# GroupNorm and attention on 16 images: GpSimd keeps sums and maxima over partitions, VectorE takes the rest

## The chip, the cores and the metric

One Trainium2 chip, of which one core runs the whole program. The time is the device time of one execution in microseconds (us), the median of three runs.

## The reference

x is (16, 512, 32, 32) in float32: 16 images ("batches" here) of C = 512 channels and N = 1024 positions. For each:

```
h    = group_norm(x, 32 groups) * gn_w + gn_b        # mean and variance over 16 channels x 1024 positions
qkv  = einsum('bchw,oc->bohw', h, qkv_w) + qkv_b
attn = softmax(q^T k / sqrt(512)) over the 1024 keys
h    = attn v
out  = x + proj_w h + proj_b
```

## The kernel before

All matmuls are done in three parts: each operand is split into a high half (fp32r) and a low half, the rest, and a product is hi*hi + hi*lo + lo*hi. So every matrix that a matmul reads has to be made twice: ScalarE copies it to `..._hi`, VectorE subtracts to get `..._lo`. The weights are folded once, in set-up: W_q^T W_k into `wm`, W_v with the projection into `pv`. The big products use a Strassen-like scheme with seven products P1 to P7 on half-size blocks; the sums that it needs are formed on VectorE and ScalarE, partly in PSUM.

Each of the five engines runs its own program (`pe_batch`, `act_batch`, `dve_batch`, `pool_batch`, `sp_batch`), which is a fixed list of operations per batch, written out by hand, with semaphores between the engines. Batch 0 and batch 15 stand by themselves, batches 1 to 14 are a loop. An engine works strictly in the order of its list: what waits holds up all that is behind it. A batch has four stages on TensorE, each of matmuls of 512 columns:

- **G**, 14 products of six matmuls (`g_product`, order in `G_ORDER`): wm times h. `s` is one of two halves of G's rows; half 0 uses PSUM banks 0 to 3, half 1 banks 4 to 7. Product (0,P6) is added onto a bank that ScalarE's `g_seed_u(0)` (L647) has filled from another.
- **S**, 28 products (`s_product`, `S_ORDER`, two rounds r): h^T G, the scores of 1024 keys by 1024 queries. The scores go to the tile `st`, with the keys on the partitions, in 8 tiles m and two chunks ch of 512 queries.
- **V**, 8 tiles of 12 matmuls (`v_tile`): h^T pv, the values with the projection already applied.
- **O**, `outputs(0)` and `outputs(1)`, 96 matmuls for each chunk: values times the exponentials, not yet divided by their sum. Chunk 0 goes to banks 0 to 3, chunk 1 to banks 4 to 7.

Around them: the softmax needs, for each query, a maximum and a sum over the keys. VectorE takes the maximum over the 8 tiles (`running_max`, L888); then GpSimd takes it over the partitions (`max_over_partitions`, L1045, a partition_all_reduce from `acc` to `tot`). VectorE subtracts it (`shift`, L894), ScalarE takes the exponential (`exponentials`, L725) and the high half (`p_hi_half`, L732), VectorE the running sum (`running_sum`, L905) and the low half (`p_lo_half`, L912). GpSimd sums over partitions (`sum_over_partitions`, L1050). V's halves are `v_hi_half` (L720) and `v_lo_half` (L917); `outputs(0)` waits for the first four v_lo and the first p_lo.

The outputs of a batch are ended late. ScalarE copies the banks to SBUF (`raw_out`, L740; chunk 0 into `ob`, chunk 1 into `xs_b`). In the next batch VectorE inverts the sums (`inverted`, L861), ScalarE adds the bias to the residual x (`residual`, L682), and GpSimd multiplies and adds (`finish`, L1037 and L1040), while S runs; SP stores the results. `raw_out(1, j)` writes into `xs_b`, where the normalized x of the next batch lies, so it waits for the last low half of h (`h_lod`), and PE's G waits for the banks through `o_ev`.

The next batch is normalized within the batch: SP loads its x into `xs_a` and `xs_b` when S has ended, VectorE takes bn_stats (`channel_stats`, L229) between the later v_lo, PE averages over the channels of a group with two small matmuls in O (`group_mean_mm`, `group_var_mm`), VectorE and GpSimd make the coefficients (`rsqrt_seed`, and `norm_coefs` with three Newton steps, L270 to L283, 15 operations on 128x4), ScalarE normalizes in place (`normalize`, L289). `h_sums`, `h_s2` and `h_s4` (L306 to L319) make the sums for the scheme, L296 and L300 the halves.

Three orders matter for what follows: on GpSimd the multiplies and adds of the previous batch's outputs stand first, then two maxima, a sum, the coefficients and the other sum; on ScalarE `raw_out(1, j)` is last in a batch and `g_seed_u(0)` first in the next; on VectorE both `inverted` are first in a batch, and the 14 running maxima stand between the sums of S.

## Time and profile before

| | us |
|---|---|
| median of 3 runs | 2266.52 |
| lowest and highest | 2266.38, 2267.7 |
| profiled execution | 2263.83 |
| its span, first to last instruction | 2262.1 |
| mean granted clock of TensorE | 0.959 of full |

The profile is of one execution. Times in its rows are us from the start of the span. PE is TensorE's matmuls, PEld its weight loads, DVE VectorE, ACT ScalarE, POOL GpSimd, SP the engine that issues the DMAs. "L912" is a line of the kernel. In brackets stands how long the engine was idle before an instruction, and what ended that; "issue" there means that no release is seen in the profile. A matmul's shown length is more than its share, since matmuls overlap; the distance from start to start counts.

A row of the windows has the stretch, its length, then busy time and count of PE, PEld, DVE, ACT and POOL, the granted clock (1.00 is 2.4 GHz), the busy share of the DMA engines, and GB/s.

### The profile page before, as it was taken

What the parts mean: (1) busy time and instruction counts of PE and PEld (TensorE: products, weight loads), DVE (VectorE), ACT (ScalarE), POOL (GpSimd) and SP (SyncE); (2) the same over time, 40 slices, a digit from 0 to 9 for tenths busy, and PEclk for the clock granted to TensorE, in tenths of its full rate; (3) what the DMA queues carried; (4) which work ended last, traced back from release to release, by engine and by line L of the source; (5) the groups of instructions that cost most, each with busy time, mean ns of one, the idle gap of its engine ahead of it and who ended that gap; (6) DMA issues with size and microseconds to landing.
All of it is one profiled execution on the core that took longest, in us unless ns stands there. A gap on an engine that the chain in (4) does not pass through costs nothing.

```text
span 2262.1 us, 26364 instructions
## 1 busy us (share of the span) xinstructions
PE 2089.7 (92%) x8864; PEld 1699.0 (75%) x8864; DVE 1596.4 (71%) x1818; ACT 1052.1 (47%) x1502; POOL 684.1 (30%) x564
## 2 busy tenths in 40 slices
PE   8999999898998999999999999999999899899998
PEld 6777777777787777777777777777777778777776
DVE  6577775867768686685767767777587776868767
ACT  6345354544544535445353444535455454553542
POOL 4032324223242231423315243142422324223141
PEclk8999999999999999999999999999999999999999
DMA  5212303123131231312314022230322303133131
GB/s 214 107 70 89 145 19 148 65 108 124 37 130 65 111 121 74 120 56 93 121 74 155 21 104 109 83 148 19 130 83 93 139 24 143 65 111 121 58 110 38
DMA packets 55800, 217.39 MB, mean 96 GB/s; under 512 B 3808, under 2 KB 3808, under 8 KB 47584
## 3 DMA queue, kind: packets, MB, share of 16 engines
q1 hardware_dynamic: 55648, 217.07, 25.6%
q8 instruction: 14, 0.23, 0.0%
q14 instruction: 10, 0.08, 0.0%
q0 software_dynamic: 128, 0.01, 0.0%
HBM read 176.70 MB, written 40.37 MB: 96 GB/s over the span
## 4 chain that ended last, share of the span: by engine, by line
PE 33%; DVE 25%; issue 22%; ACT 10%; POOL 9%; POOLq 0%; ACTq 0%; DVEq 0%; DMA 0%
PE ps L348 11%; PE ps L349 11%; PE ps L350 11%; DVE acc L888 5%; DVE h_lo L300 4%; DVE st L894 4%; POOL tot L1050 3%; DVE acc L905 2%; DVE res L306 2%; ACT xs_b L289 2%; POOL newt L272 1%; DVE v_lo L917 1%; POOL newt L274 1%; POOL tot L1045 1%; ACT g_hi L674 1%
## 5 line engine op out<-in xcount | busy, mean ns | idle before, releaser
L348 PE MATMUL ps<-pt_hi,v_hi 128*128 128x512 f32 x1024 | 416.7, 407 | 88.9 <-DVE v_lo L917 86.5
L349 PE MATMUL ps<-pt_lo,v_hi 128*128 128x512 f32 x1024 | 410.0, 400 | 0.0
L350 PE MATMUL ps<-pt_hi,v_lo 128*128 128x512 f32 x1024 | 408.5, 399 | 0.0
L348 PE MATMUL ps<-g_hi,h_hi 128*128 128x512 f32 x896 | 354.1, 395 | 13.7 <-DVE g_lo L854 7.7
L349 PE MATMUL ps<-g_lo,h_hi 128*128 128x512 f32 x896 | 349.0, 389 | 0.0
L350 PE MATMUL ps<-g_hi,h_lo 128*128 128x512 f32 x896 | 348.9, 389 | 0.0
L725 ACT ACTIVATE st<-st 128x1024 f32<-128x1024 f32 x128 | 135.0, 1055 | 362.9 <-DVE st L894 361.8
L348 PEld LDWEIGHTS ps<-pt_hi,v_hi 128*128 128x128 f32 x1024 | 199.8, 195 | 136.9 <-DVE pt_lo L912 95.6
L888 DVE TENSOR_TENSOR acc<-acc,st 128x512 f32<-128x512 f32 x192 | 246.5, 1284 | 62.2 <-ACT st L712 50.1
L912 DVE TENSOR_TENSOR pt_lo<-st,pt_hi 128x1024 fp32r<-128x1024 f32 x128 | 156.8, 1225 | 134.2 <-ACT pt_hi L732 122.8
L348 PE MATMUL ps<-h_hi,wm_hi 128*128 128x512 f32 x448 | 191.7, 428 | 59.0 <-ACT ps L647 56.7
L894 DVE TENSOR_TENSOR st<-st,tot 128x1024 f32<-128x1024 f32 x128 | 165.7, 1325 | 108.9 <-POOL tot L1045 108.9
L1050 POOL PARTITION_ALL_REDUCE tot<-acc x32 | 132.4, 4137 | 344.1 <-DVE acc L905 255.7
L350 PEld LDWEIGHTS ps<-pt_hi,v_lo 128*128 128x128 f32 x1024 | 199.1, 194 | 43.4
L349 PEld LDWEIGHTS ps<-pt_lo,v_hi 128*128 128x128 f32 x1024 | 200.4, 196 | 40.7
L348 PEld LDWEIGHTS ps<-g_hi,h_hi 128*128 128x128 f32 x896 | 168.1, 188 | 67.5 <-ACT ps L691 16.7
L348 PE MATMUL ps<-pv_hi,h_hi 128*128 128x512 f32 x512 | 199.2, 389 | 0.0
L349 PE MATMUL ps<-pv_lo,h_hi 128*128 128x512 f32 x512 | 199.2, 389 | 0.0
L350 PE MATMUL ps<-pv_hi,h_lo 128*128 128x512 f32 x512 | 199.2, 389 | 0.0
L1040 POOL TENSOR_TENSOR ob<-ob,res 128x512 f32<-128x512 f32 x60 | 87.3, 1455 | 364.3 <-ACT res L682 360.8
L350 PEld LDWEIGHTS ps<-g_hi,h_lo 128*128 128x128 f32 x896 | 168.2, 188 | 35.5
L349 PEld LDWEIGHTS ps<-g_lo,h_hi 128*128 128x128 f32 x896 | 168.3, 188 | 33.4
(124 smaller groups left out, 3576.0 us busy)
## 6 DMA issues: line engine op xcount, KB each, us to landing
wm_hi<-wm_keep SPq DMA_DIRECT2D x15, 1792.0 KB, 7.6
wm_lo<-wm_keep SPq DMA_DIRECT2D x15, 1792.0 KB, 11.5
pv_hi<-pv_keep SPq DMA_DIRECT2D x16, 1536.0 KB, 6.3
pv_lo<-pv_keep SPq DMA_DIRECT2D x16, 1536.0 KB, 9.6
xs_b<-in_x SPq DMA_DIRECT2D x17, 1024.0 KB, 4.9
xs_a<-in_x SPq DMA_DIRECT2D x16, 1024.0 KB, 6.9
res<-in_x SPq DMA_DIRECT2D x16, 1024.0 KB, 5.0
res<-in_x SPq DMA_DIRECT2D x60, 256.0 KB, 2.6
```

The lines of the kernel that those rows point to most:

```text
L289: nc.scalar.activation(xs_tile(j), xs_tile(j), ACT.Identity, bias=hb[:, j:j + 1], scale=ha[:, j:j + 1]).then_inc(h_full, 1)
L300: nc.vector.tensor_tensor(h_lo[:, p, :, :], H_FROM[p], h_hi[:, p, :, :].bitcast(F32), ALU.subtract).then_inc(h_lod, 1)
L306: nc.vector.tensor_tensor(hsum, A21, A22, ALU.add).then_inc(h_sum, 1)
L348: nc.tensor.matmul(ps[:, bank, :], lh, rh, start=first, stop=False, skip_group_check=seeded)
L349: nc.tensor.matmul(ps[:, bank, :], lh, rl, start=False, stop=False, skip_group_check=seeded)
L350: return nc.tensor.matmul(ps[:, bank, :], ll, rh, start=False, stop=last, skip_group_check=seeded)
L725: nc.scalar.activation(st[:, ms, ch, :], st[:, ms, ch, :], ACT.Exp, scale=SCALE).then_inc(exped, 1)
L888: nc.vector.tensor_tensor(acc[:, ch, :], acc[:, ch, :] if other is None else st[:, other, ch, :], st[:, m, ch, :], ALU.max).then_inc(maxed, 1)
L894: nc.vector.tensor_tensor(st[:, ms, ch, :], st[:, ms, ch, :], tot[:, ch, :].unsqueeze(1).broadcast_to([P, 2, CH]), ALU.subtract).then_inc( ...
L912: nc.vector.tensor_tensor(pt_lo[:, ms, ch, :], st[:, ms, ch, :], pt_hi[:, ms, :].bitcast(F32), ALU.subtract).then_inc(p_lod, 1)
L1040: nc.gpsimd.tensor_tensor(ob_tile(ch, j), ob_tile(ch, j), res[:, j, :], ALU.add).then_inc(fin, 1)
L1050: nc.gpsimd.partition_all_reduce(tot[:, ch, :], acc[:, ch, :], P, RADD).then_inc(sum_all, 1)
```

## The change

- `norm_coefs` runs on VectorE in the loop (on GpSimd in set-up only). GpSimd has only the two maxima and two sums of a batch.
- `raw_out`, `residual` and GpSimd's `finish` go. Instead VectorE multiplies each output bank by the inverse sum on its way from PSUM to SBUF (`divided`), and later adds bias and residual in one operation (`finish`). `divided(0, j)` stands between the parts of the next batch's h, `divided(1, j)` first in the next batch, in the order 0, 2, 1, 3. The reciprocals move to the end of the batch.
- The second half of the residual comes in one DMA instead of four.
- The next batch's statistics move from O into S. For that, its x is loaded earlier: channels 0 to 255 as a copy into `ob`, once the first store is done, and channels 256 to 511 into `xs_b`, once the second store is done; `xs_a` is loaded after S as before. The two small matmuls move from O to the tiles 0 and 2 of V, into bank 7 instead of 4.
- `normalize` stands before `p_hi_half(1, 0)` instead of after `p_hi_half(1, 2)`, and the first high half of h before `p_hi_half(1, 3)`.
- In G's halves (0,P5) moves behind (1,P2), and `s_seed_u(0, 1)` ahead of `g_hi_half(1, P5)`.

The diff, cut to its core:

```diff
-    GH_ORDER = [(0, P1), (0, P7), (0, P6), (0, P2), (0, P4), (1, P1), (0, P3), (0, P5),
-                (1, P7), (1, P2), (1, P6), (1, P4), (1, P3), (1, P5)]
+    GH_ORDER = [(0, P1), (0, P7), (0, P6), (0, P2), (0, P4), (1, P1), (0, P3), (1, P7),
+                (1, P2), (0, P5), (1, P6), (1, P4), (1, P3), (1, P5)]
...
+    O_ORDER = [0, 2, 1, 3]
+    O_EV = {**{j: j + 1 for j in range(CT)}, **{CT + j: CT + k + 1 for k, j in enumerate(O_ORDER)}}
...
-    STAT_BANK = 4
+    STAT_BANK = 7
...
         def channel_stats(dve, b, part):
             j, half = divmod(part, 2)
-            if part == 0:
-                dve.wait_ge(x_in, at(b, 32, 32))
-            nc.vector.bn_stats(bn[:, j, half, :], xs_tile(j)[:, half * CH:(half + 1) * CH]).then_inc(stat, 1)
+            first = isinstance(b, int) and b == 0
+            if first and part == 0:
+                dve.wait_ge(x_in, 32)
+            if not first and part == 0:
+                dve.wait_ge(xa_copy_in, at(b, 16, 0))
+            if not first and part == CT:
+                dve.wait_ge(xb_in, at(b, 16, 0))
+            src = xs_tile(j)[:, half * CH:(half + 1) * CH] if first or j >= 2 else ob[:, part, :]
+            nc.vector.bn_stats(bn[:, j, half, :], src).then_inc(stat, 1)
...
-        def norm_coefs(pool, b):
-            pool.wait_ge(stat, at(b, STATS, STATS))
+        def norm_coefs(eng, b):
+            eng.wait_ge(stat, at(b, STATS, STATS))
...
# pe_batch, v_tile and outputs
+                if m == 5 and nxt is not None:
+                    pe.wait_ge(stat, at(nxt, STATS, STATS - 1))
...
-                    if nxt is not None and ch == 0 and m == 4:
-                        pe.wait_ge(v_lod, at(b, NT, 5))
-                        group_mean_mm(pe, nxt, STAT_BANK)
-                    if nxt is not None and ch == 0 and m == 6:
-                        group_var_mm(pe, nxt, STAT_BANK)
-                    if nxt is not None and ch == 1 and m == 0:
-                        pe.wait_ge(stat, at(nxt, STATS, STATS - 1))
...
             for m in range(NT):
+                if nxt is not None and m == 0:
+                    pe.wait_ge(s_out7, at(b, 4, 4))
+                    group_mean_mm(pe, nxt, STAT_BANK)
+                if nxt is not None and m == 2:
+                    group_var_mm(pe, nxt, STAT_BANK)
                 v_tile(m)
...
# act_batch, the end of a batch
             exponentials(1, 0)
             exponentials(1, 1)
+            if nxt is not None:
+                for j in range(CT):
+                    normalize(act, nxt, j)
             p_hi_half(1, 0)
             exponentials(1, 2)
             p_hi_half(1, 1)
             exponentials(1, 3)
             p_hi_half(1, 2)
             if nxt is not None:
-                for j in range(CT):
-                    normalize(act, nxt, j)
+                act.wait_ge(v_mm, at(b, NT, NT))
+                h_hi_half(act, nxt, H_ORDER[0])
             p_hi_half(1, 3)
             if nxt is not None:
-                for j in range(CT):
-                    raw_out(0, j)
-                act.wait_ge(v_mm, at(b, NT, NT))
-                h_act(act, nxt)
-                for j in range(CT):
-                    raw_out(1, j)
+                for p in H_ORDER[1:]:
+                    h_hi_half(act, nxt, p)
...
# dve_batch
+            def divided(ch, j):
+                if ch == 0:
+                    dve.wait_ge(o_mm, at(b, 2 * NT, NT))
+                    dve.wait_ge(inverse, at(b, 2, 1))
+                else:
+                    dve.wait_ge(o_mm, at(b, 2 * NT, 0))
+                    dve.wait_ge(inverse, at(b, 2, 0))
+                    dve.wait_ge(h_lod, at(b, HN, HN))
+                nc.vector.tensor_tensor(ob_tile(ch, j), ps[:, 4 * ch + j, :], tot[:, ch, :], ALU.mult).then_inc(o_ev, 1)
+
+            def finish(ch, j):
+                if j == 0:
+                    dve.wait_ge(res0_in if ch == 0 else res1_in, at(b, 16, 0))
+                    dve.wait_ge(o_ev, at(b, 2 * CT, 0))
+                nc.vector.scalar_tensor_tensor(out=ob_tile(ch, j), in0=ob_tile(ch, j), scalar=obias[:, j:j + 1],
+                                               in1=res[:, j, :], op0=ALU.add, op1=ALU.add).then_inc(fin, 1)
...
             if before is not None:
-                inverted(0)
-                inverted(1)
+                for j in O_ORDER:
+                    divided(1, j)
...
+            if before is not None:
+                for j in range(CT):
+                    finish(0, j)
             running_max(0, 0, 1)
             s_c22(0, 0)
             s_c22(0, 1)
             s_c21(0, 0)
             running_max(1, 4, 5)
             s_c21(0, 1)
+            if before is not None:
+                for j in range(CT):
+                    finish(1, j)
...
             running_max(0, 3)
+            if nxt is not None:
+                for part in range(CT):
+                    channel_stats(dve, nxt, part)
             s_c22(1, 0)
+            if nxt is not None:
+                channel_stats(dve, nxt, CT)
             s_c22(1, 1)
+            if nxt is not None:
+                channel_stats(dve, nxt, CT + 1)
             s_c21(1, 0)
+            if nxt is not None:
+                channel_stats(dve, nxt, CT + 2)
+            s_c21(1, 1)
             running_max(1, 6)
-            s_c21(1, 1)
             running_max(0, 6)
             running_max(0, 7)
+            if nxt is not None:
+                channel_stats(dve, nxt, CT + 3)
+                channel_means(dve, nxt)
             running_max(1, 7)
             running_max(1, 2)
             running_max(1, 3)
+            if nxt is not None:
+                group_deviation(dve, nxt, STAT_BANK)
             shift(0, 0)
             shift(0, 1)
             v_lo_half(0)
             running_sum(0, 0)
             p_lo_half(0, 0)
+            if nxt is not None:
+                rsqrt_seed(dve, nxt, STAT_BANK)
+                norm_coefs(dve, nxt)
             shift(0, 2)
...
+            shift(1, 0)
+            shift(1, 1)
+            v_lo_half(4)
+            v_lo_half(5)
+            shift(1, 2)
+            v_lo_half(6)
+            v_lo_half(7)
+            shift(1, 3)
             running_sum(1, 0)
             p_lo_half(1, 0)
             running_sum(1, 1)
             p_lo_half(1, 1)
             running_sum(1, 2)
+            running_sum(1, 3)
+            inverted(0)
             p_lo_half(1, 2)
+            if nxt is not None:
+                h_sums(dve, nxt)
+                h_lo_half(dve, nxt, P1)
             p_lo_half(1, 3)
             if nxt is not None:
+                for j in range(CT):
+                    divided(0, j)
+                h_rest(dve, nxt)
+            inverted(1)
...
# sp_batch
             if before is not None:
-                for j in range(CT):
-                    sp.wait_ge(fin, at(b, 2 * CT, j + 1 - 2 * CT))
-                    sp.dma_start(res[:, j:j + 1, :],
-                                 one_batch(xv, before, slice(j, j + 1), hi)).then_inc(res1_in[j], 16)
+                sp.wait_ge(fin, at(b, 2 * CT, CT - 2 * CT))
+                sp.dma_start(res[:, :, :], one_batch(xv, before, slice(0, CT), hi)).then_inc(res1_in, 16)
                 sp.dma_start(one_batch(ov, before, slice(0, CT), lo), ob[:, :, :]).then_inc(stored[0], 16)
                 sp.wait_ge(fin, at(b, 2 * CT, 0))
                 sp.dma_start(one_batch(ov, before, slice(0, CT), hi),
                              xs_b[:, :, :].rearrange("p k (h n) -> p (k h) n", h=2)).then_inc(stored[1], 16)
+                sp.wait_ge(stored[0], at(b, 16, 0))
+            else:
+                sp.wait_ge(h_lod, HN)
+            if nxt is not None:
+                sp.dma_start(ob[:, :, :].rearrange("p (j h) n -> p j (h n)", h=2),
+                             one_batch(xv, nxt, slice(0, 2), slice(0, N))).then_inc(xa_copy_in, 16)
+            if before is not None:
                 sp.wait_ge(stored[1], at(b, 16, 0))
             if nxt is not None:
+                sp.dma_start(xs_b[:, :, :], one_batch(xv, nxt, slice(2, 4), slice(0, N))).then_inc(xb_in, 16)
                 sp.wait_ge(s_mm, at(b, SN, SN))
-                sp.dma_start(xs_b[:, :, :], one_batch(xv, nxt, slice(2, 4), slice(0, N))).then_inc(x_in, 16)
-                sp.dma_start(xs_a[:, :, :], one_batch(xv, nxt, slice(0, 2), slice(0, N))).then_inc(x_in, 16)
+                sp.dma_start(xs_a[:, :, :], one_batch(xv, nxt, slice(0, 2), slice(0, N))).then_inc(xa_in, 16)
```

`h_rest` is the old `h_dve` without `h_sums` and the first low half.

## Rows read from the trace of the kernel before

**Rows 1.** The page's first part: busy time, share of the span, instructions.

```profile
PE 2089.7 (92%) x8864; PEld 1699.0 (75%) x8864; DVE 1596.4 (71%) x1818; ACT 1052.1 (47%) x1502; POOL 684.1 (30%) x564
```

**Rows 2.** Timeline of PE: first matmuls of G in batches 1 and 15.

```profile
176.95 0.39 PE L348 MATMUL ps<-h_hi,wm_hi 128*128 128x512 f32 x1
...
2115.84 0.39 PE L348 MATMUL ps<-h_hi,wm_hi 128*128 128x512 f32 x1
```

**Rows 3.** Windows of one batch: G, S, V, wait, start and rest of O.

```profile
869.95:894.36 24.41, 20.67 (x85) 16.67 (x84) 18.39 (x18) 11.87 (x21) 1.28 (x1) 0.93 0.11 43
894.36:934.17 39.81, 39.00 (x170) 31.31 (x168) 24.20 (x29) 19.78 (x34) 18.62 (x13) 1.00 0.36 132
934.17:955.93 21.76, 21.76 (x97) 17.84 (x95) 14.20 (x14) 8.27 (x11) 7.63 (x5) 1.00 0.38 145
955.93:961.93 6.00, 0.16 (x2) 0.04 (x1) 5.86 (x8) 4.46 (x8) 0.00 (x0) 0.95 0.79 294
961.93:965.80 3.87, 3.87 (x11) 3.11 (x12) 3.73 (x6) 0.12 (x1) 2.49 (x1) 0.64 1.00 430
965.80:1007.40 41.60, 41.60 (x187) 34.44 (x187) 32.03 (x41) 20.42 (x22) 13.31 (x17) 1.00 0.01 6
```

**Rows 4.** Timeline of PE in that batch: the two long waits.

```profile
876.56 0.80 PE L348 MATMUL ps<-h_hi,wm_hi 128*128 128x512 f32 x1 [3.74 <-ACT ps L647]
...
961.93 0.77 PE L348 MATMUL ps<-pt_hi,v_hi 128*128 128x512 f32 x1 [5.84 <-DVE v_lo L917]
```

**Rows 5.** Timeline of ACT ahead of the first wait.

```profile
873.96 2.07 ACT L740 ACTIVATE xs_b<-ps 128x512 f32<-128x512 f32 x4 [1.29 <-DVE h_lo L300]
875.88 0.63 ACT L647 ACTIVATE ps<-ps 128x512 f32<-128x512 f32 x1
```

**Rows 6.** Timeline of POOL in that batch: its all-reduces.

```profile
944.81 3.59 POOL L1045 PARTITION_ALL_REDUCE tot<-acc  x2 [6.52 <-issue]
963.31 4.22 POOL L1050 PARTITION_ALL_REDUCE tot<-acc  x1 [14.91 <-DVE acc L905]
...
995.15 4.12 POOL L1050 PARTITION_ALL_REDUCE tot<-acc  x1 [5.88 <-issue]
```

**Rows 7.** The view of line 1045: ns min/median/max, first and last start.

```profile
L1045 POOLq MODIFY_POOL_CONFIG  x32: 11/11/11, 106.7 to 2186.4; - x32
L1045 POOL PARTITION_ALL_REDUCE tot<-acc x32: 1802/1839/1875, 114.1 to 2193.7; - x32
```

**Rows 8.** Timeline of DVE in that batch.

```profile
932.56 7.08 DVE L888 TENSOR_TENSOR acc<-acc,st 128x512 f32<-128x512 f32 x5
946.65 3.23 DVE L894 TENSOR_TENSOR st<-st,tot 128x1024 f32<-128x1024 f32 x2 [7.00 <-POOL tot L1045]
...
961.10 0.68 DVE L917 TENSOR_TENSOR v_lo<-ps,v_hi 128x512 fp32r<-128x512 f32 x1
...
996.08 3.27 DVE L306 TENSOR_TENSOR res<-xs_a,xs_b 128x1024 f32<-128x1024 f32 x1
```

**Rows 9.** Timeline of DVE in batch 0: the last five maxima.

```profile
104.82 3.87 DVE L888 TENSOR_TENSOR acc<-acc,st 128x512 f32<-128x512 f32 x5
```

**Rows 10.** Groups by line and shape: busy us, mean ns, idle before.

```profile
L854 DVE SCALAR_TENSOR_TENSOR g_lo<-st,gbias,g_hi 128x512 fp32r<-128x512 f32 x32 | 24.1, 752 | 5.1 <-ACT g_hi L674 3.0
...
L229 DVE BATCH_NORM_STATS2 bn<-xs_a 128x6 f32<-128x512 f32 x64 | 40.8, 681 | 3.8 <-DMA xs_b<-in_x 3.8
...
L921 DVE TENSOR_TENSOR ps<-ps,tot 128x512 f32<-128x512 f32 x8 | 5.6, 694 | 5.6 <-PE ps L350 5.5
...
L248 DVE TENSOR_TENSOR dsq<-dmean 128x16 f32<-128x16 f32 x16 | 2.8, 175 | 0.6
```

**Rows 11.** DMA issues: KB each, median us to landing.

```profile
xs_a<-in_x SPq DMA_DIRECT2D x16, 1024.0 KB, 6.9
res<-in_x SPq DMA_DIRECT2D x16, 1024.0 KB, 5.0
...
out<-xs_b SPq DMA_DIRECT2D x15, 1024.0 KB, 4.2
```

More of the change, by code:

```diff
@@ L152, in group_norm_attention @@
         x_in, small_in = sem("x_in"), sem("small_in")
+        xa_in, xa_copy_in, xb_in = sem("xa_in"), sem("xa_copy_in"), sem("xb_in")
         w_in = [[sem(f"w_in{k}{t}") for t in range(CT)] for k in range(4)]
@@ L171, in group_norm_attention @@
         o_mm, o_ev = sem("o_mm"), sem("o_ev")
[L172 to L174 removed]
+        res0_in, res1_in, fin = sem("res0_in"), sem("res1_in"), sem("fin")
         scaled, done = sem("scaled"), sem("done")
@@ L288, in normalize @@
                 act.wait_ge(coef, at(b, COEFS, COEFS))
+                if not (isinstance(b, int) and b == 0):
+                    act.wait_ge(xa_in, at(b, 16, 0))
             nc.scalar.activation(xs_tile(j), xs_tile(j), ACT.Identity, bias=hb[:, j:j + 1],
@@ L776, in act_batch @@
             s_seed_y(0, 1)
-            if before is not None:
-                for j in range(CT):
-                    residual(0, j)
             s_c12(0, 0)
@@ L789, in act_batch @@
             s_seed_y(1, 1)
-            if before is not None:
-                for j in range(CT):
-                    residual(1, j)
             s_c12(1, 0)
@@ L928, in last_outputs @@
             def last_outputs(ch):
-                dve.wait_ge(sum_all, at(b, 2, ch + 1))
-                nc.vector.reciprocal(tot[:, ch, :], tot[:, ch, :]).then_inc(inverse, 1)
                 dve.wait_ge(last_in, 32)
@@ L1050, in sum_over_partitions @@
                 nc.gpsimd.partition_all_reduce(tot[:, ch, :], acc[:, ch, :], P, RADD).then_inc(sum_all, 1)
-            if before is not None:
-                for ch in range(2):
-                    for j in range(CT):
-                        finish(ch, j)
-                pool.wait_ge(fin, at(b, 2 * CT, 0))
             max_over_partitions(0)
```

106 lines of the change are left out of this document (28 added, 78 removed).

## The prediction

> **What bounds the kernel now.** The page's first part comes first: TensorE is busy for 92% of the span, no other engine for more than 71% [rows 1]. The question is what the rest costs, and it is answered by batch. The first matmul of batch 1 starts at 176.95, that of batch 15 at 2115.84, so the 14 batches between take 138.49 us each [rows 2]. The windows cut one of them into stages [rows 3]. In V 96 matmuls take 21.76 us at full clock, 0.2267 each; the 540 matmuls of a batch (G 84, S 168, V 96, O 192) then need 19.04 + 38.09 + 21.76 + 43.53 = 122.4 us. The stages took 24.41, 39.81, 21.76, 6.00 of waiting, and 45.47: lost are 5.4 in G, 1.7 in S, 6.0 ahead of O and 1.9 at O's start, 15.0 in this batch and 16.1 in the mean. The start of O has a granted clock of 0.64, of which part is the lower level (1.2 of 2.4 GHz): the engine had stood still for 5.8 us before.
>
> The rows of PE name both waits [rows 4]. Ahead of O it waits for the fourth v_lo of VectorE. In G, after two products, it waits for the copy of `g_seed_u(0)`, which sits on ScalarE behind `raw_out(1, j)`, and these wait for the last h_lo [rows 5].
>
> Why is v_lo late? GpSimd's row of the max over partitions stands 6.52 us idle before it starts, while the sum after it starts as soon as its data is there, and the last sum, behind small multiplies, is again 5.88 late [rows 6]. The line's own view shows a MODIFY_POOL_CONFIG ahead: the first at 106.7, the all-reduce at 114.1, though GpSimd had had nothing to do for long [rows 7]. So each change between elementwise work and an all-reduce costs 6 to 7 us, after the wait and not during it. VectorE's maxima are slow too: five took 7.08 us beside GpSimd's multiplies and adds [rows 8], and 3.87 in batch 0 without them [rows 9].
>
> **What the change does**, with t = 0 at a batch's first G product. GpSimd keeps all-reduces alone, so no steady batch has a swap; the maxima run at 0.69 to 0.79. VectorE gets 8 `divided` at 0.69 (a PSUM tile times tot), 8 `finish`, and 15 coefficient operations at 0.175 + 0.03, 3.1 us [rows 10]. ScalarE loses 16 copies and residual additions: those of chunk 1 stood ahead of g_seed_u(0). Its normalize moves ahead of p_hi(1, 0), 4 at 1.2; p_hi(1, 0) is wanted only at the middle of O, over 8 us later, so that costs nothing.
>
> `finish` reads two SBUF tensors. The nearest row is a scalar_tensor_tensor with st and g_hi, both SBUF: 752 ns, so I take 0.75, 6.0 us a batch; the bounds are 0.69 (a tensor_tensor) and 1.6, what a maximum took while it shared with GpSimd [rows 8, 10], which is idle then. The Trainium skill (Vector Engine (DVE) Microarchitecture Reference, section 7, Points that are easy to get wrong) says that this form with two SBUF sources that are not bf16 halves throughput. The 752 ns row speaks against that here; by the rule the eight would cost 6 us more, of which the last four, 3.0, delay the second store and x behind it; past the margin of rival 2 that is some 2.2 us a batch, and the time 2099.
>
> *G.* The four `divided(0, j)` and all of h_lo are now done before O ends (below), and g_seed_u(0) finds ScalarE free: of the 5.4 lost nothing stays. New on VectorE's queue at the batch's start is `divided(1, j)`, which waits for O's last matmul and the second reciprocal, with g_u4_sum(0) behind it. The reciprocal ends near 1.6 into G; bank 4 is free at 2.3, where G wants it at 5.4 (after four products of 1.36), and g_u4_sum(0) ends at 5.1, where PE wants it at 8.2.
>
> *S.* The 1.7 are seams, waits of PE of under 1 us between S's first products. S's second product needs the low half of (1,P7), which now comes two VectorE operations earlier, ahead of (0,P5). Between 0 and 1.7 I keep 0.5. S ends at 19.0 + 38.1 + 0.5 = 57.7.
>
> *VectorE in S.* A product is six matmuls, 1.36 us, so each of S's 28 has its time. The last g_lo follows S's sixth product and ends near 27.5, four finishes by 30.2. The residual's second half is issued then and lands in 5.0 [rows 11], so finish(1, j) end near 39.5. The store, then the copy of x into ob (6.9 as second of two transfers) lands near 46.9; x's other half starts when the second store is done and lands near 50.7 [rows 11]. Four bn_stats at 0.68 fit behind the maximum of tile (0,3) at 48.2, before s_c22(1,0), whose product ends at 50.9. Of the others three fit between the sums that wait for PE, and the last maximum of chunk 0 ends 0.2 after S. On SP the loads of xs_a and of the next G's weights stay behind waits on PE that come later anyway, and have over 25 us until they are needed.
>
> *S to O.* With S's end as zero: the eighth bn_stats and the reduction end at 0.9, and PE, whose mean matmul is now the first in V, waits for that: V starts at 1.1. GpSimd's first max runs from 0.3 to 2.1. Three maxima of chunk 1 take 2.4, of which one meets this all-reduce: the shift that met one took 2.09 instead of 1.21 (two 3.23), so 0.9 more [rows 8]; five small operations follow and end at 5.1. From the start of the two shifts to the end of the fourth v_lo it took 946.65 to 961.78, 15.1 [rows 8], in which VectorE had hardly a gap; the seed and coefficients now stand inside, 3.5. So v_lo(3) ends at 23.7, O starts at 23.9. V by itself ends at 1.1 + 21.8 + 0.3 = 23.2. This stretch was 27.8.
>
> *O.* It needs 43.5. The all-reduce of the sums now meets the shifts of chunk 1: the operation that met one took 3.27 instead of 1.22 [rows 8]; 2 us, for which v_lo(4) to (7) have room until 10.9 into O. From v_lo(3) to p_lo(1,3) VectorE has 9 sums (0.69), 5 p_lo, 4 shifts, 2 sums and one h_lo of h (1.22 each), 4 v_lo (0.62, as they overlap), one reciprocal (3.3) and those 2 us: 28.6, and some 1 of waits. That ends 7.8 after O's middle, where PE wants it at 16.3. divided(0, j) then take 2.6, the rest of h 9.6 and the second reciprocal 3.3: 23.3, where the second half of O lasts 21.8. The 1.5 over is the reciprocal's end in G, above; no matmul waits for it. Reciprocal beside an all-reduce is in no row: between no cost (one SBUF input) and 2.05 (the case of 3.27), I take 0, and the 2.05 would be within what G leaves.
>
> Batch: 19.0 + 38.6 + 23.9 + 43.5 = 125.0; I add 0.2 for the handover: 125.2. Batch 0 keeps its swap, as set-up leaves elementwise code loaded, and has seed and coefficients in the path: + 3.5 - 1.2 of seams = + 2.3. Batch 15 took 2262.1 - 2115.84 = 146.3; without what the pictured batch loses (5.4, 1.2, 6.0, 1.9) it is 131.8. Sum: 176.95 + 2.3 + 14 x 125.2 + 131.8 = 2063.9. The profiled execution lies 1.7 above its span (2263.83 to 2262.1), and the median of three 2.7 above that: **2068 us**.
>
> **The rivals.**
> 1. *The clock falls at the two short waits.* Each of about 1 us is forecast for every batch. A fall cost 1.9 in O and about 1.5 in G, so 1.7; both in 14 batches are 48 us: 2116, one 2092. For it: both falls of now follow waits. Against: those were 5.8 and 3.7 us, while S, with seams of 0.7, has clock 1.00 [rows 3]. 0.15.
> 2. *The next batch's x comes late.* VectorE's queue stands behind `xa_copy_in` and `xb_in`, with s_c22(1,0) and s_c22(1,1) behind them, and PE behind those. The margin is 0.5 to 1 us; past it a late microsecond costs one. If each of the three steps in its chain (residual 5.0, second store 4.2 to 6.9, x about 5) takes 1.3 longer, a batch grows by 3: 2110, and with one fall of the clock 2134. For it: the copy of x reads 1 MB a second time and shares the queue with two stores. Against: no 1 MB row is above 6.9 [rows 11]. 0.19. The same mechanism at its worst is the case that ends *slower*: the old time returns at 14.2 us a batch, when x's second half lands after t = 65; with all three steps at twice the rows (some 16 more, less the margin) a batch is 15.1 + 1.7 longer: 2303. 0.03.
> 3. *The swap stays in the loop*, say because each batch's first all-reduce reloads. Shifts then start 6.5 later, and the fall of the clock stays: 125.2 + 6.5 + 1.7 = 133.4, 2183. Against: a sum that follows a max starts with no such wait [rows 6]. 0.05.
> 4. *No wait is left.* The eight bn_stats and small operations fit better than I walked, and all-reduces hold nothing up: 122.4 + 0.5 = 122.9, 2036. 0.10.
>
> **How the numbers follow.** The forecast has 0.48, as no single step of it is doubtful but several margins are under 1 us. The range of 8 in 10 runs from 2038 to 2130: it takes in the finishes at their upper bound, rival 1, and rival 2 up to 1.2 us late in each step with a fall of the clock, and leaves out 3, the slow end of 2 and the lower end of 4. Within 0.2% (4.5 us, about what a measurement here can tell from no change) lies only what is between rival 2 and its worst, 0.02 of its 0.19. Slower by more is that worst: 0.03. All else is faster: 0.95.
>
> **What would show it.** Right: MODIFY_POOL_CONFIG only before batch 0; the max all-reduce starts within 0.5 us of its maximum; L888's mean near 0.7 us; PE's wait for g_seed_u in G gone, that before O under 1.5 us, a new one of about 1 us before V; GpSimd busy below 220 us instead of 684; G starts 125 us apart. Wrong: waits of VectorE for a DMA at bn_stats (rival 2); half-clock stretches in V or O of later batches (rival 1); 6 us idle before each max (rival 3). The prediction falls if the period exceeds 129, or if PE waits in O for p_lo.

## The result and the profile after the change

The kernel after the change takes **2052.1 us** (median of 4 runs, 2051.86 to 2053.57) against 2266.45 of the kernel before beside it. The ratio is 0.9054, with a 95% interval of 0.9039 to 0.907: 214 us less. The forecast was 2068, the range 2038 to 2130. The profiled execution took 2051.86 at a span of 2050.1.

The page's first part, which answers to [rows 1]:

```profile
PE 2013.2 (98%) x8864; PEld 1661.4 (81%) x8864; DVE 1668.6 (81%) x2283; ACT 926.7 (45%) x1262; POOL 200.8 (10%) x99
```

TensorE does the same 8864 matmuls, now over 98% of the span. GpSimd fell from 684.1 to 200.8 us, of which the all-reduces of maxima and sums are 177.5. The timeline of PE gives the batches (answering to [rows 2]) and the one wait that a steady batch has:

```profile
179.84 0.39 PE L353 MATMUL ps<-h_hi,wm_hi 128*128 128x512 f32 x1
...
859.37 0.38 PE L246 MATMUL ps<-msum,gavg 128*128 128x4 f32 x2 [1.07 <-DVE msum L242]
...
1919.20 0.39 PE L353 MATMUL ps<-h_hi,wm_hi 128*128 128x512 f32 x1
```

(1919.20 - 179.84) / 14 = **124.24 us** a batch instead of 138.49: 14.25 less. The windows of one batch, in the stages of [rows 3] (the columns after the length: busy time of PE, PEld, DVE, ACT and POOL, granted clock, DMA share, GB/s): G, S, the wait, V with its four small matmuls for the statistics, O.

```profile
801.02:820.06 19.04, 19.04 (x85) 15.77 (x84) 11.23 (x18) 10.04 (x17) 0.00 (x0) 1.00 0.09 33
820.06:858.13 38.07, 38.07 (x169) 31.35 (x167) 28.04 (x44) 13.97 (x24) 0.00 (x0) 1.00 0.59 220
858.13:859.59 1.46, 0.39 (x3) 0.22 (x3) 1.43 (x4) 0.60 (x1) 0.88 (x1) 1.00 0.48 42
859.59:881.72 22.13, 22.13 (x100) 18.36 (x100) 20.82 (x43) 11.89 (x15) 2.68 (x2) 1.00 0.11 45
881.72:925.24 43.52, 43.52 (x193) 36.04 (x192) 41.53 (x38) 20.16 (x20) 7.45 (x2) 1.00 0.25 93
```

G, S and O take what their matmuls take. The wait in G, the seams in S, the wait ahead of O and its half-clock start are gone; the clock is 1.00 throughout. What is left is the 1.46 between S and V. The list of PE's waits over the whole run (total, times, longest) says the same: only the first line recurs from batch to batch.

```profile
PE ps L246 <- DVE msum L242: 16.1, 15, 1.2
...
PE ps L353 <- DVE v_lo L918: 4.2, 1, 4.2
```

The 4.2 is batch 0, whose max still comes late.

For GpSimd, the view of the max over partitions (now line 1056), beside [rows 7]:

```profile
L1056 POOL PARTITION_ALL_REDUCE tot<-acc x32: 1782/1782/2575, 113.6 to 1980.3; - x32
L1056 POOLq MODIFY_POOL_CONFIG  x2: 11/11/11, 105.6 to 105.6; - x2
```

MODIFY_POOL_CONFIG stands there at 105.6 alone, in batch 0. GpSimd's timeline of the batch shown, beside [rows 6], has an idle time before each all-reduce that ends with VectorE's data, and none that ends with "issue":

```profile
858.71 1.78 POOL L1056 PARTITION_ALL_REDUCE tot<-acc  x1 [78.16 <-DVE acc L889]
862.09 1.78 POOL L1056 PARTITION_ALL_REDUCE tot<-acc  x1 [1.60 <-DVE acc L889]
882.50 4.22 POOL L1061 PARTITION_ALL_REDUCE tot<-acc  x1 [18.63 <-DVE acc L906]
901.58 3.23 POOL L1061 PARTITION_ALL_REDUCE tot<-acc  x1 [14.85 <-DVE acc L906]
```

VectorE's groups by line (busy time, mean ns | idle time before): the maxima at 721 ns, the `finish` operations at 744 and 745.

```profile
L889 DVE TENSOR_TENSOR acc<-acc,st 128x512 f32<-128x512 f32 x192 | 138.4, 721 | 86.6 <-ACT st L710 72.5 <-DVE acc L889 3.6 <-ACT st L714 0.5
...
L861 DVE SCALAR_TENSOR_TENSOR xs_b<-xs_b,obias,res 128x512 f32<-128x512 f32 x60 | 41.0, 745 | 0.0
L861 DVE SCALAR_TENSOR_TENSOR ob<-ob,obias,res 128x512 f32<-128x512 f32 x60 | 41.0, 744 | 0.0
```

### The profile page after: what moved, and what is told of

Its sections match the earlier page's. It is cut to its first block, busy times and chain, and to the rows that moved or that the text cites. A ratio compares the mean times of both kernels' runs of the same rounds, so it can differ in the third digit from the quotient of the medians.

```text
span 2050.1 us, 25663 instructions
## 1 busy us (share of the span) xinstructions
PE 2013.2 (98%) x8864; PEld 1661.4 (81%) x8864; DVE 1668.6 (81%) x2283; ACT 926.7 (45%) x1262; POOL 200.8 (10%) x99
## 4 chain that ended last, share of the span: by engine, by line
PE 95%; DVE 3%; issue 1%; ACT 0%; DMA 0%; POOL 0%; DVEq 0%; SPq 0%; ACTq 0%; POOLq 0%
PE ps L353 31%; PE ps L354 31%; PE ps L355 31%; DVE acc L889 1%; DVE bn L238 1%; DVE h_lo L311 0%; PE ps L403 0%; DVE st L895 0%; PE ps L246 0%; DMA raw<-in_qkv_w 0%; DVE msum L242 0%; DVE pt_lo L913 0%; PE ps L266 0%; ACT pt_hi L730 0%; DVE acc L906 0%
## 5 line engine op out<-in xcount | busy, mean ns | idle before, releaser
L353 PE MATMUL ps<-pt_hi,v_hi 128*128 128x512 f32 x1024 | 400.1, 391 | 6.6 <-DVE v_lo L918 4.2
L354 PE MATMUL ps<-pt_lo,v_hi 128*128 128x512 f32 x1024 | 399.9, 390 | 0.0
L355 PE MATMUL ps<-pt_hi,v_lo 128*128 128x512 f32 x1024 | 399.8, 390 | 0.0
L353 PEld LDWEIGHTS ps<-pt_hi,v_hi 128*128 128x128 f32 x1024 | 193.2, 189 | 47.6 <-DVE pt_lo L913 7.4
L354 PEld LDWEIGHTS ps<-pt_lo,v_hi 128*128 128x128 f32 x1024 | 193.1, 189 | 40.2
L723 ACT ACTIVATE st<-st 128x1024 f32<-128x1024 f32 x128 | 135.2, 1056 | 170.6 <-DVE st L895 169.5
L889 DVE TENSOR_TENSOR acc<-acc,st 128x512 f32<-128x512 f32 x192 | 138.4, 721 | 86.6 <-ACT st L710 72.5
L895 DVE TENSOR_TENSOR st<-st,tot 128x1024 f32<-128x1024 f32 x128 | 187.4, 1484 | 6.4 <-POOL tot L1056 6.4
L1056 POOL PARTITION_ALL_REDUCE tot<-acc x32 | 58.3, 1825 | 1254.2 <-DVE acc L889 1197.0
L353 PE MATMUL ps<-h_hi,wm_hi 128*128 128x512 f32 x448 | 175.7, 392 | 2.8 <-DVE ps L808 2.1
L354 PE MATMUL ps<-h_lo,wm_hi 128*128 128x512 f32 x448 | 175.2, 391 | 0.0
```

Of the source, the lines that this page charges most:

```text
L353: nc.tensor.matmul(ps[:, bank, :], lh, rh, start=first, stop=False, skip_group_check=seeded)
L354: nc.tensor.matmul(ps[:, bank, :], lh, rl, start=False, stop=False, skip_group_check=seeded)
L355: return nc.tensor.matmul(ps[:, bank, :], ll, rh, start=False, stop=last, skip_group_check=seeded)
L723: nc.scalar.activation(st[:, ms, ch, :], st[:, ms, ch, :], ACT.Exp, scale=SCALE).then_inc(exped, 1)
L889: nc.vector.tensor_tensor(acc[:, ch, :], acc[:, ch, :] if other is None else st[:, other, ch, :], st[:, m, ch, :], ALU.max).then_inc(maxed, 1)
L895: nc.vector.tensor_tensor(st[:, ms, ch, :], st[:, ms, ch, :], tot[:, ch, :].unsqueeze(1).broadcast_to([P, 2, CH]), ALU.subtract).then_inc( ...
```

## The experiments

The theory has two parts. By a change of code is meant the 6 to 7 us that GpSimd stands still between elementwise work and an all-reduce, with a MODIFY_POOL_CONFIG at their start. The wait ahead of O comes from such a change ahead of the max. The wait in G comes from the 15 operations of the small coefficients, which take 8.6 us on GpSimd and 2.9 on VectorE (measured below) and hold up `normalize` and all that stands behind it. (GpSimd changes its code ahead of the second sum too; whether that is on a path is read below.) The rivals: that VectorE merely became faster when it stopped sharing with GpSimd; that the new order of the queues did it; and, for what the new schedule depends on, that x has room or has none. Periods of a batch are again the mean of the 14 between the first matmuls of G in batches 1 and 15.

**One half of the change at a time, from the kernel before.** First only the small coefficients:

```diff
...
-        def norm_coefs(pool, b):
+        def norm_coefs(eng, b):
...
+                norm_coefs(dve, nxt)
...
-            if nxt is not None:
-                norm_coefs(pool, nxt)
...
```

> The kernel before, with one part of the change: the 15 coefficient operations on VectorE behind the seed, all else as it was. Theory of two separate waits: normalize starts some 5.4 us earlier (3.1 us on VectorE instead of 8.6 on GpSimd), the chain of h and with it raw_out(1) and g_seed_u(0) too, so PE's wait in G (3.7 us and the clock after it) goes and the wait ahead of O stays: 14 batches by 5.4, 2190 (2175 to 2210). Rival (only what is on the path of the maximum counts, and G's wait is set by raw_out behind h whatever the coefficients do): 2255 to 2270.

Measured: 2183.22, ratio 0.9641 (0.9625 to 0.9657), 81 us less than 2264.18 beside it. Then only the division and the residual. `raw_out` still copies the banks to SBUF, and VectorE works on the copies; ScalarE's `residual` goes:

```diff
...
-                nc.scalar.activation(res[:, j, :], res[:, j, :], ACT.Identity,
-                                     bias=obias[:, j:j + 1]).then_inc(res_b, 1)
...
+                nc.vector.tensor_tensor(ob_tile(ch, j), ob_tile(ch, j), tot[:, ch, :], ALU.mult).then_inc(fin_mul, 1)
...
+                nc.vector.scalar_tensor_tensor(out=ob_tile(ch, j), in0=ob_tile(ch, j), scalar=obias[:, j:j + 1],
+                                               in1=res[:, j, :], op0=ALU.add, op1=ALU.add).then_inc(fin, 1)
...
-                nc.gpsimd.tensor_tensor(ob_tile(ch, j), ob_tile(ch, j), tot[:, ch, :], ALU.mult).then_inc(fin_mul, 1)
...
-                nc.gpsimd.tensor_tensor(ob_tile(ch, j), ob_tile(ch, j), res[:, j, :], ALU.add).then_inc(fin, 1)
...
```

> The kernel before, with the other part: the multiply by the inverse and the addition of bias and residual on VectorE at the places that the change gives them (16 operations, from the copies of raw_out in SBUF), none of it on GpSimd, ScalarE's 8 residual operations gone; coefficients still on GpSimd. Theory: GpSimd goes from the last sum of a batch to the next maximum without a swap and the maxima of VectorE run at 0.7 us, so the wait ahead of O goes with its clock (6.0 + 1.9 in 15 batches), the wait in G stays: 2266 - 118 = 2148 (2135 to 2165). Rival (VectorE's 11 us of added work in S delay the maxima as much as the swap did): 2230 or more.

Measured: 2146.11, ratio 0.9472 (0.9456 to 0.9488), 118 us less. Each half removes one of the two waits and leaves the other. PE's waits with the coefficients alone moved:

```profile
PE ps L348 <- DVE v_lo L917: 87.9, 16, 6.4
PE ps L348 <- DVE g_lo L854: 7.4, 15, 0.5
```

and with the division alone moved:

```profile
PE ps L348 <- ACT ps L647: 56.6, 16, 3.8
PE ps L348 <- DVE g_lo L839: 7.7, 16, 0.5
```

The wait for v_lo ahead of O belongs to the division, the wait for `g_seed_u(0)` in G to the coefficients. The two have different causes. With the coefficients alone moved, GpSimd's timeline shows the max behind a change of code, and both sums on time:

```profile
912.96 3.59 POOL L1046 PARTITION_ALL_REDUCE tot<-acc  x2 [6.14 <-issue]
931.46 4.22 POOL L1051 PARTITION_ALL_REDUCE tot<-acc  x1 [14.91 <-DVE acc L905]
959.54 4.22 POOL L1051 PARTITION_ALL_REDUCE tot<-acc  x1 [23.86 <-DVE acc L905]
```

With the division alone moved, the max comes on time, and a change of code stands ahead of the second sum. The timelines of GpSimd, ScalarE and VectorE around it:

```profile
936.86 0.57 POOL L270 TENSOR_TENSOR newt<-rstd 128x4 f32<-128x4 f32 x1 [15.72 <-DVE rstd L263]
...
945.21 0.20 POOL L283 TENSOR_TENSOR hb<-gnb,hm 128x4 f32<-128x4 f32 x1
951.13 4.27 POOL L1038 PARTITION_ALL_REDUCE tot<-acc  x1 [5.72 <-issue]
```

```profile
945.45 2.38 ACT L289 ACTIVATE xs_a<-xs_a,hb,ha 128x1024 f32<-128x1024 f32 x2 [8.10 <-POOL hb L283]
```

```profile
967.41 6.56 DVE L846 RECIPROCAL tot<-tot 128x512 f32<-128x512 f32 x2
```

That change of code is on no path: the sum ends at 955.40, and VectorE reads it first in the second of the two reciprocals, which start at 967.41 behind all of h. What holds up G is the coefficients themselves: 8.55 us from 936.86 to 945.41, with `normalize` idle for 8.10 until they are there. On VectorE, in the run before, the same 15 take 2.9, and `normalize` is idle for 2.41, 5.7 less:

```profile
952.72 2.38 ACT L289 ACTIVATE xs_a<-xs_a,hb,ha 128x1024 f32<-128x1024 f32 x2 [2.41 <-DVE hb L283]
```

The period of a batch falls by 5.4. Sharing has a part in this: of the 15 operations on GpSimd the eight beside VectorE's running sums took 0.52 to 1.25 each, the seven after VectorE had come to rest (943.41) took 0.20. By these rows some 4.5 of the 8.55 are sharing, an estimate; no run had them on GpSimd with VectorE at rest.

The change of code ahead of the coefficients themselves is hidden. In the kernel before, the first sum of [rows 6] ends at 967.53, MODIFY_POOL_CONFIG stands right there, and the first product starts at 980.72, 0.1 after the seed is ready:

```profile
L270 POOLq MODIFY_POOL_CONFIG  x2: 88/88/88, 967.5 to 967.5; - x2
```

The short waits for g_lo, the seams of S, stay in both, so they belong to the rest of the change; the forecast gives them to the new order of the low halves, which no run tries alone. 81 + 118 = 199 of the 212 to 214 us. The other 13 to 15, about 0.9 a batch, are a balance that the runs do not split: the seams give back 1.7 a batch, the new wait between S and V takes 1.46, and the handover and the other orders are in it too.

**The change of code put back, alone.** The kernel after the change, with one product of a 128x4 constant with itself on GpSimd at the start of each batch from the second on, 0.19 us of work whose result nobody reads:

```diff
...
+            if before is not None:
+                nc.gpsimd.tensor_tensor(junk[:, :], c15[:, :], c15[:, :], ALU.mult).then_inc(junk_at, 1)
             max_over_partitions(0)
```

> The changed kernel, with one multiply of 128x4 constants on GpSimd at the start of each batch from 1 on, which nothing waits for and which stands some 55 us before the maximum is ready. Theory of the swap (each change between elementwise work and an all-reduce on GpSimd costs 6 to 7 us, paid after the all-reduce's wait): the max over partitions starts 6 us after its data instead of 0.2, the shifts 3 to 4 us later than now, v_lo(3) is then some 3.5 us behind the end of V, and the clock falls once a batch (1.7 to 2.4): 5 to 6 us a batch, 2105 to 2140. Rival (the old wait came from GpSimd's traffic beside VectorE's maxima, not from the swap; or the swap is done while GpSimd idles): no change, 2050 to 2057.

Measured: 2156.6, ratio 0.9517 (0.9501 to 0.9533); +104.5, half of the gain undone by an instruction of 0.19 us in each of 15 batches. GpSimd's timeline and PE's list of waits:

```profile
824.79 0.19 POOL L1066 TENSOR_TENSOR junk<-c 128x4 f32<-128x4 f32 x1 [6.75 <-issue]
905.98 3.59 POOL L1058 PARTITION_ALL_REDUCE tot<-acc  x2 [81.00 <-issue]
```

```profile
PE ps L355 <- DVE v_lo L920: 64.7, 16, 4.2
```

GpSimd had been idle for 74 of these 81 us when the maximum was ready, and still the max came late: MODIFY_POOL_CONFIG stands at 898.7, when the all-reduce was due, and not before. Ahead of this all-reduce a `sem_inc` stands between the wait and the instruction, ahead of the coefficients above nothing does; whether that decides when the code is changed was not tried.

The mechanism is as expected; the time is 17 us above the expected range. What was priced too low is the wait, not the clock. Over the 14 batches a batch is 7.2 longer: 5.0 of it are V with the wait ahead of O, where 3.5 had been expected, and 2.2 are O (1.5 to 3.0 from batch to batch), where 1.7 to 2.4 had been. The windows of the batch shown: the wait, and O in two parts.

```profile
921.76:926.32 4.56, 0.39 (x2) 0.03 (x1) 4.42 (x7) 3.93 (x6) 0.00 (x0) 1.00 0.67 233
926.32:932.21 5.89, 5.89 (x19) 4.70 (x20) 5.75 (x5) 0.29 (x2) 4.22 (x1) 0.71 1.00 426
932.21:971.55 39.34, 39.34 (x176) 32.56 (x174) 36.67 (x35) 19.39 (x19) 3.42 (x2) 1.00 0.07 24
```

O takes 5.89 + 39.34 = 45.23 instead of 43.52: 1.7 for the stretch at a granted clock of 0.71, part of it at the lower level (1.2 of 2.4 GHz). With 4.33 of waiting (4.56 less one step of 0.23) that is 6.0 of the 6.5 by which this batch is longer. The 118 of the division cannot be set against this 104.5: taking the division off GpSimd also ended the sharing beside VectorE's last maxima (7.08 for five in [rows 8], 3.87 without in [rows 9]), and the two schedules differ in the rest. What the sharing had cost ahead of O in the kernel before was not parted from the change of code.

**The same, with the change of code paid early.** Right behind that product, an all-reduce of a constant whose result nobody reads:

```diff
...
+                nc.gpsimd.partition_all_reduce(junk2[:, :], gavg[:, :], P, RADD).then_inc(junk_at, 1)
...
```

> The kernel of the run with the swap put back, and right behind the small multiply an all-reduce of a 128x128 constant that nothing needs. Theory (the swap is paid when the next all-reduce comes up, so an early one takes it out of the path): GpSimd swaps twice a batch, but both while it has nothing else to do, and the max starts within 0.5 us of its data: 2052 (2049 to 2058). Rival (what costs is having elementwise work on GpSimd at all, wherever it stands): 2140 to 2160, as with the swap put back.

Measured: 2053.76, ratio 0.9058 (0.9042 to 0.9074), the time of the kernel without either. GpSimd's timeline:

```profile
913.49 0.19 POOL L1067 TENSOR_TENSOR junk<-c 128x4 f32<-128x4 f32 x1 [6.77 <-issue]
919.57 1.94 POOL L1068 PARTITION_ALL_REDUCE junk<-gavg  x1 [5.89 <-issue]
```

The two changes (6.77 and 5.89) are still paid, but while GpSimd has nothing else to do. So it is not the elementwise instruction that costs 104 us but that the next all-reduce in need of the code is on the path. The Trainium skill (GPSIMD Engine Reference, section 2.1, Instruction dispatch) says that the first call to freshly loaded code pays a load of about 6 us that shows as no instruction of its own; the 5.89 here, and 6.14 and 5.72 above, agree.

**Sharing alone.** Eight multiplies of 128x512 on GpSimd in S, and the early all-reduce behind them, so that no change of code is on the path:

```diff
...
+                pool.wait_ge(s_mm, at(b, SN, 8))
+                pool.wait_ge(pv_in, at(b, 32, 32))
+                for k in range(8):
+                    nc.gpsimd.tensor_tensor(junk[:, :], pv_hi[:, 0, :].bitcast(F32), pv_lo[:, 0, :].bitcast(F32), ALU.mult).then_inc(junk_at, 1)
...
+                nc.gpsimd.partition_all_reduce(junk2[:, :], gavg[:, 0:96], P, RADD).then_inc(junk_at, 1)
```

> The kernel after, with eight GpSimd multiplies of 128x512 (a pair of weight halves into a spare tile) in each batch from the second on, behind S's eighth product, where GpSimd used to do its part of the division, and then an all-reduce of a constant, so that no change of GpSimd's code is left ahead of the first max (an earlier run priced that at nothing). Their results are not used. Theory: sharing with GpSimd slows VectorE by itself (a maximum took 1284 ns beside it and 721 without); over some 17 us of overlap VectorE loses about 7 us, of which its slack in S hides part, finish(1, j) and the next x come 3 to 6 us later than now, where 2 are spare: 1 to 4 us a batch, 2067 to 2112. L889, L861 and L238 are then slower inside that stretch, and VectorE waits for a DMA at L238. Rival: all that the elementwise work on GpSimd cost was the change of code ahead of the all-reduce, and VectorE's slack takes the rest: 2050 to 2057, with no wait at L238.

Measured: 2053.89 (2051.93 to 2057.11), ratio 0.9054 (0.9038 to 0.907): no difference. The theory that sharing slows VectorE so that time is lost fell, in this schedule. GpSimd's multiplies ran from 845.51 to 857.89 in this batch; VectorE's timeline there:

```profile
845.81 5.00 DVE L891 TENSOR_TENSOR acc<-acc,st 128x512 f32<-128x512 f32 x3 [0.20 <-DVE acc L891]
852.38 1.53 DVE L891 TENSOR_TENSOR acc<-acc,st 128x512 f32<-128x512 f32 x1 [1.58 <-ACT st L712]
853.84 2.46 DVE L240 BATCH_NORM_STATS2 bn<-ob 128x6 f32<-128x512 f32 x4
856.23 0.66 DVE L869 TENSOR_TENSOR st<-ps,st 128x512 f32<-128x512 f32 x1
```

Maxima beside a multiply take 1.5 to 1.7 instead of 0.75 each, but bn_stats (one SBUF input) and sums with a PSUM input are not slowed. The Trainium skill (SBUF — State Buffer, section Who interferes with whom) says that a VectorE instruction with two SBUF inputs contends with a GpSimd instruction that reads SBUF, through a shared read interface; these rows agree. The four slow maxima lose some 3.5 us in a stretch in which VectorE waits for ScalarE anyway. The early all-reduce ended only at 864.9, so that the first max started 2.1 behind its last maximum (862.80); VectorE had other work meanwhile. What sharing would cost beside the last three maxima, which have no such room, was not tried.

**The margin of x.** The load of the next batch's second half waits for the 22nd of S's 28 products:

```diff
+                sp.wait_ge(s_mm, at(b, SN, SN - 6))
                 sp.dma_start(xs_b[:, :, :], one_batch(xv, nxt, slice(2, 4), slice(0, N))).then_inc(xb_in, 16)
```

> The changed kernel, with the load of x's second half for the statistics held until S's 22nd product, some 5 us later than it goes out now. It lands near 54.2 after G's start instead of 49.1; bn_stats of it stands at 51.2. Theory (a late microsecond past the margin of 2.1 costs one, through the mean matmul at the head of V): VectorE waits 3 us for the DMA, V starts 3 us later, 42 us in 14 batches: 2094, and up to 2125 if the clock falls behind a wait of 4.3 us. Rival (VectorE catches up in its idle time before S's end, the statistics are not on the path): 2052 to 2060.

Measured: 2126.16, ratio 0.9387 (0.9372 to 0.9403); 129.50 a batch, 5.26 more. That is 1 us above the time expected for the case that the clock falls. VectorE's timeline shows the wait, the windows what follows it (the wait of PE, then V with the small matmuls of the mean at its head), in a batch of 129.71:

```profile
881.62 0.69 DVE L238 BATCH_NORM_STATS2 bn<-xs_b 128x6 f32<-128x512 f32 x1 [2.95 <-DMA xs_b<-in_x]
```

```profile
884.26:888.34 4.08, 0.39 (x3) 0.00 (x1) 3.84 (x8) 0.60 (x1) 0.67 (x1) 0.91 0.62 197
888.34:913.55 25.21, 25.21 (x100) 20.69 (x101) 23.13 (x45) 12.12 (x15) 4.13 (x3) 0.88 0.02 10
```

The load was issued 49.3 into the batch instead of 44.1. Of these 5.2 us VectorE waits 2.95, and PE comes to the mean's matmul 3.85 behind S instead of 1.24, so some 2.2 to 2.6 were spare; past that a late microsecond costs about one. And V from that matmul on takes 25.21 instead of 22.35 (859.37 to 881.72 in the kernel after): the clock fell behind a wait of 3.7, as it had not behind one of 1.07.

**The wait that is left.** The mean's matmuls go one tile of V later (and the variance's with them):

```diff
-                if nxt is not None and m == 0:
+                if nxt is not None and m == 1:
...
-                if nxt is not None and m == 2:
+                if nxt is not None and m == 3:
```

> The changed kernel, with the two small statistics matmuls at V's tiles 1 and 3 instead of 0 and 2. Theory (the 1.46 us ahead of V is PE standing in order behind the mean matmul, while V's own inputs are there): that wait goes; V then ends at 79.3 after G's start, before the fourth v_lo at 80.0, so 0.7 comes back ahead of O: 15 batches by 0.7, 2041 (2036 to 2046). Rival (V's first tile has to wait for PSUM or for pv anyway): 2051 to 2053.

Measured: 2046.92, ratio 0.903 (0.9017 to 0.9044), 6 above the expected 2041 and just outside its range; 123.74 a batch, 0.5 less. Most of the wait was not removed but moved: V starts at once, and PE waits ahead of O instead, 0.57 in a steady batch (the 4.2 is batch 0).

```profile
PE ps L353 <- DVE v_lo L918: 12.2, 15, 4.2
```

So VectorE's chain from the last maxima to v_lo(3) is the next limit, and on it stand the 15 small coefficients. They go behind p_lo(0, 3):

```diff
             if nxt is not None:
-                norm_coefs(dve, nxt)
...
+            if nxt is not None:
+                norm_coefs(dve, nxt)
```

> The run before this one, and the 15 coefficient operations moved from behind p_lo(0,0) to behind p_lo(0,3), still ahead of normalize by 5 us. Theory (VectorE's chain from the shifts to the fourth v_lo is what O would wait for, and the coefficients are 3.1 us of it): no wait is left in a batch, 122.9 instead of 124.24: 2032 (2028 to 2037). Rival (O waits for p_lo or ScalarE as well): no better than with the mean matmul moved alone.

Measured: 2028.85, ratio 0.8949 (0.8935 to 0.8963), 122.89 a batch. In PE's list no wait recurs from batch to batch any more; those of V and of O (1.6 and 1.2) are there once, in batch 0.

Last, batch 0, where set-up leaves GpSimd with elementwise code: an all-reduce of a constant at the end of GpSimd's set-up, into a tile that is written again later.

```diff
+            nc.gpsimd.partition_all_reduce(tot[:, 0, 0:P], gavg[:, :], P, RADD).then_inc(preload, 1)
...
+            if before is None:
+                pool.wait_ge(preload, 1)
             max_over_partitions(0)
```

> The run before this one, and an all-reduce of a constant at the end of GpSimd's set-up, which nothing but the first maximum waits for. Theory (batch 0 still pays the swap, 7 us on its maximum, which shows as 4.3 us ahead of its O and a fall of the clock after it): both go, 6 to 7 us less: 2025 (2022 to 2029). Rival (batch 0's wait is the set-up's late start and not the swap): as the run before.

Measured: 2025.86 (2023.85 to 2027.55), ratio 0.8935 (0.892 to 0.8949), the best version here. The time is as forecast, the step is not: 3.0 us less than the version before it, where 6 to 7 had been expected, as that version had come out 3 below its own forecast. The intervals of the two overlap, so the step rests on the trace: batch 0 takes 128.8 instead of 132.1. GpSimd's timeline: the load is paid in set-up, and the first max starts when VectorE's data is there.

```profile
64.99 1.09 POOL L458 PARTITION_ALL_REDUCE tot<-gavg  x1 [5.85 <-issue]
108.05 1.79 POOL L1059 PARTITION_ALL_REDUCE tot<-acc  x1 [41.96 <-DVE acc L891]
```

## Why the prediction was right, and where its sizes were off

For the wait ahead of O the mechanism held: it came from GpSimd's change of code ahead of the max, one such change put back cost 104.5 us, and paid early it cost nothing. For the wait in G the prediction named the chain (`g_seed_u(0)` behind `raw_out(1, j)` behind the last h_lo) and the coefficients' 3.1 us on VectorE, but not what had made that chain late. It expected the wait to end because h is done early and ScalarE's copies go. The run with the coefficients alone moved shows that their 8.6 us on GpSimd were enough: the copies still stand there, and the wait is gone.

The sum was 16 us too high, and its terms show where:

| term | forecast | measured | difference in the time |
|---|---|---|---|
| G | 19.0 | 19.04 | +0.6 |
| S with its seams | 38.6 | 38.07 | -7.4 over 14 batches |
| end of S to O | 23.9 | 23.59 (1.46 + 22.13) | -4.3 |
| O and handover | 43.5 + 0.2 | 43.52 | -2.5 |
| batch 1's start | 179.25 | 179.84 | +0.6 |
| batch 15 | 131.8 | 130.9 | -0.9 |
| median over profile | 2.7 | 0.2 | -2.5 |

- **The largest term mis-sized is S's seams**: of 1.7 I had kept 0.5, and none is left after the change.
- **The step whose reasoning failed is the O wait of 0.7.** I had v_lo(3) end 23.7 behind S; the timeline of VectorE has it end at 880.97, 22.8 behind. The difference is in the 15.1 that I took over from [rows 8] for the stretch from the shifts to v_lo(3): it holds a pair of shifts that met an all-reduce, 3.23. Here the two shifts met one for 0.4 us only:

```profile
862.20 0.95 DVE L257 TENSOR_TENSOR dsq<-dmean 128x16 f32<-128x16 f32 x1
...
863.49 2.35 DVE L895 TENSOR_TENSOR st<-st,tot 128x1024 f32<-128x1024 f32 x2
...
883.55 4.40 DVE L895 TENSOR_TENSOR st<-st,tot 128x1024 f32<-128x1024 f32 x2
...
901.20 3.35 DVE L843 RECIPROCAL tot<-tot 128x512 f32<-128x512 f32 x1
```

  2.35 for two, 0.9 less. The second max (862.09 to 863.87) met one of the small operations instead, dsq, at 0.95 where [rows 10] have 0.175. Of the other 0.9, added for a maximum beside the first all-reduce, 0.4 came (2.65 for the three maxima, 2.28 for three without), and the small operations ended 5.4 behind S, against 5.1. So V itself was the later one, O started 0.75 after v_lo(3) was ready, and PE did not wait.
- **The wait ahead of V** was forecast at 1.1; the mean's matmul starts 1.24 behind S (859.37 to 858.13), and with it the window is 1.46. Its cause is as forecast: the eighth bn_stats stands behind chunk 0's last maxima, so msum ends after S.
- **The all-reduce of the sums** meets a shift as forecast: 4.40 for two, 2.0 over 2 x 1.2. The reciprocal beside an all-reduce, taken at no cost between 0 and 2.05, is 3.35 (901.20) while the all-reduce runs from 901.58: no cost.
- **`finish` at 0.75** is 744 to 745 ns. The Trainium skill's rule (Vector Engine (DVE) Microarchitecture Reference, section 7, Points that are easy to get wrong) does not hold for this form here: neither its doubled duration nor its 2099 came.
- **Rival 1, the clock.** It did not fall behind the wait that came: idle of about 1.1 in 14 batches, granted clock 1.00. Its price was too low, though: the 1.7 came from one batch, with 1.9 in O, while O's mean over the 14 batches of the kernel before is 45.97, 2.4 over its matmuls. In the experiments a fall cost 2.2 in the mean (the change of code put back) and 2.9 in the batch shown (x late). With 3.7 of idle it fell, with 1.07 not; where between them it begins was not tried.
- **Rival 2, x.** The price of about 1:1 held; the margin is 2.2 to 2.6 instead of 0.5 to 1. The transfers of the chain took what the rows gave or little more (the residual 5.6 over both halves). The first store, ahead of the copy into `ob`, took 8.3, above every 1 MB row of before, and still the copy was in time:

```profile
res<-in_x SPq DMA_DIRECT2D x31, 1024.0 KB, 5.6
...
xs_b<-in_x SPq DMA_DIRECT2D x17, 1024.0 KB, 5.0
...
ob<-in_x SPq DMA_DIRECT2D x15, 1024.0 KB, 6.9
out<-ob SPq DMA_DIRECT2D x15, 1024.0 KB, 8.3
```

- **Rival 3** is excluded by the view of line 1056. **Rival 4**, no wait left, was the case of the two moves behind the change: 122.89 a batch, where 122.9 had been worked out for it. That they agree so closely is chance: the 0.5 in it was for seams, of which none is left, and V takes 0.5 more than its 96 matmuls, with the small ones of the statistics in it.

What stays open: how the last 13 to 15 us divide between the handover and the new orders; what sharing costs next to the last maxima, and what it had cost there in the kernel before; how much of the coefficients' time on GpSimd was sharing; and when GpSimd changes its code during a wait and when only after it.

## What to carry to other kernels

A small instruction can cost far more than its own time (0.19 us here, 7 us a batch) if it makes an engine change its code and the next use of the other code is on the path: give such an engine one kind of work, or let it run the other kind once, early, on anything. When two waits stand in a batch, remove one cause at a time and see which wait goes: here the division on GpSimd owned one and the small coefficients the other, and together they explain 199 of 212 us. That the same change of code stands in two places does not make it the cause in both: ask who reads the late result, and when. When a contention is priced from a row, check by the times of the schedule that the two operations will meet; the pair of shifts priced here hardly did.

## What the runs showed of the hardware that was not expected

- GpSimd's change costs in both directions: 6.75 and 6.77 ahead of an elementwise product of 0.19 us behind an all-reduce, 5.7 to 6.1 ahead of an all-reduce behind elementwise work. 74 us of idle time ahead of the all-reduce did not help; an unneeded all-reduce did. Ahead of the coefficients in the kernel before, the change was made during GpSimd's 13 us of waiting and cost nothing.
- Twelve microseconds of GpSimd multiplies beside VectorE lengthened only the operations with two SBUF inputs (0.75 to between 1.5 and 1.7), not bn_stats and not sums that read PSUM (0.66). GpSimd's own small operations on 128x4 took 0.52 to 1.25 beside VectorE's running sums and 0.20 without.
- One wait of 3.7 to 4.2 us costs another 1.5 to 3.0 behind it, in stretches with a granted clock of 0.71 and 0.88 in the batches shown; waits of 1.07 cost only themselves.
